# Every engine's list of work newly ordered in all ten steps of a chunked recurrence

**Trace summary.** The page is one execution under the profiler, slowest core; times in us unless marked ns, Lnnn a source line. Parts: engine busy times, 40 slices in busy tenths (PEclk is TensorE's granted clock), DMA queues, the critical chain, the costliest instruction groups (busy, mean ns, idle before and its releaser), DMA issues.

```text
span 464.8 us, 24925 instructions; the slowest of 8 cores (448.7 to 464.8 us)
## 1 busy us (share of the span) xinstructions
PE 387.5 (83%) x11536; PEld 281.7 (61%) x11536; DVE 257.6 (55%) x599; ACT 152.2 (33%) x402; POOL 145.3 (31%) x184
## 2 busy tenths in 40 slices
PE   7785796759889889989998799676889689798975
PEld 5564564646657666766766567555566557575653
DVE  3729766766567486657647753644534342422455
ACT  2083226412542553253243314403034111213222
POOL 1103320623045335416424523225230242220310
PEclk9987679958979999999999769857689967979995
DMA  6950000000000000000000000000000000000000
GB/s 135 301 191 4 1 3 26 4 2 4 4 4 4 4 6 4 4 4 5 4 4 4 3 3 6 4 3 4 1 5 4 4 4 4 4 4 3 3 25 25
DMA packets 6296, 9.64 MB, mean 21 GB/s; under 512 B 1904, under 2 KB 4272, under 8 KB 5936
## 3 DMA queue, kind: packets, MB, share of 16 engines
q1 hardware_dynamic: 6192, 8.05, 6.1%
HBM read 7.52 MB, written 0.52 MB: 17 GB/s over the span
## 4 chain that ended last, share of the span: by engine, by line
PE 72%; issue 8%; DVE 8%; ACT 7%; DVEq 0%; ACTq 0%
PE ps L535 8%; PE ps L412 5%; PE ps L629 5%; PE ps L359 5%; PE ps L435 4%; PE ps L579 4%; PE ps L571 4%; PE ps L468 3%; PE ps L378 3%; PE ps L591 3%; PE ps L598 3%; ACT L899 3%; PE ps L558 3%; PE ps L352 3%; PE ps L549 3%
## 5 line engine op out<-in xcount | busy, mean ns | idle before, releaser
L1263 POOL TENSOR_TENSOR bk<-bk,tot 128x512 f32<-128x512 f32 x40 | 54.3, 1358 | 82.6 <-PE ps L535 82.6
L1268 POOL TENSOR_TENSOR dec<-state,tot_chunk 128x128 f32<-128x128 f32 x63 | 30.8, 489 | 140.2 <-DVE state L1587 140.2
L1587 DVE TENSOR_TENSOR state<-dec,ps 128x128 f32<-128x128 f32 x63 | 18.0, 285 | 61.5 <-PE ps L629 61.1
L535 PE MATMUL ps<-bk,ar 64*32 64x32 f32 x3200 | 42.1, 209 | 7.3 <-issue 4.3
L535 PEld LDWEIGHTS ps<-bk,ar 64*32 64x32 f32 x3200 | 36.9, 121 | 14.6 <-issue 11.9
L900 ACT ACTIVATE pp<-ps 128x64 f32<-128x64 f32 x64 | 14.3, 223 | 94.4 <-PE ps L591 94.0
L1545 DVE TENSOR_TENSOR ar<-ar,tot 128x256 f32<-128x256 f32 (+1 forms) x40 | 32.7, 816 | 18.5 <-PE ps L535 18.5
L1415 DVE SCALAR_TENSOR_TENSOR mtmp<-ps,prm,dx 128x256 f32<-128x256 f32 x72 | 30.3, 477 | 21.6 <-PE ps L412 21.6
L412 PE MATMUL ps<-mixt,w_x_B 32*128 32x256 f32 x144 | 27.1, 504 | 7.0 <-ACT mixt L900 6.7
L900 ACT ACTIVATE zs<-ps 128x64 f32<-128x64 f32 x64 | 14.3, 223 | 52.5 <-PE ps L598 52.5
L1533 DVE COPY_PREDICATED gq<-c_mask_g,ps 128x256 f32<-128x256 int32 (+1 forms) x40 | 25.9, 646 | 9.0 <-PE ps L535 9.0
(11 more groups left out here) (170 smaller groups left out, 828.9 us busy)
## 6 DMA issues: line engine op xcount, KB each, us to landing
x_in<-x SPq DMA_DIRECT2D x6, 256.0 KB, 4.4
w_wi<-w_wi_dram SPq DMA_DIRECT2D x1, 1024.0 KB, 8.6
w_wo<-w_wo_dram SPq DMA_DIRECT2D x1, 1024.0 KB, 11.5
x_own<-x SPq DMA_DIRECT2D x2, 256.0 KB, 6.2
w_lora_B<-w_lora_B_dram SPq DMA_DIRECT2D x1, 512.0 KB, 9.7
out<-xmt SPq DMA_DIRECT2D x4, 128.0 KB, 1.7
w_kW<-w_kW_dram SPq DMA_DIRECT2D x1, 256.0 KB, 4.5
w_vW<-w_vW_dram SPq DMA_DIRECT2D x1, 256.0 KB, 5.0
```

The costliest lines, as they stand in the source:

```text
L535: last = mm(packed(dst, m), a[half(h), q, g, h // 2, t], left(bk[half(h), :, g, h // 2, t], m), start=True, stop=True)
L1263: tt(v, v, d, ALU.mult).then_inc(S("bk_scaled"), 1)
L1268: tt(dec[:, :, :], state[:, :, :], tot_chunk[steps["chain"] % 2][:, g, :, j].unsqueeze(2).to_broadcast([128, 2, N]), ALU.mult).then_inc(S( ...
```

**Timings so far.**

- median of 3 runs: 464.59 us
- profiled execution: its time, its span: 466.57 us, 464.8 us
- TensorE matmul busy (PE): 387.5 us, 83%
- VectorE, ScalarE, GpSimd busy: 257.6, 152.2, 145.3 us
- chain that ended last: PE 72%, issue 8%, DVE 8%, ACT 7%
- mean granted TensorE clock, slowest core: 0.870
- spans of the cores, their clocks: 448.7 to 464.8 us, 0.912 to 0.870

**Task.**

```python
xn = _layernorm(x)
xd = x[None] + dx[None] * (lambdas + einsum(tanh(xm @ x_A), x_B))     # six mixed inputs
v = v_in @ vW.T; r = r_in @ rW.T; g = tanh(g_in @ g_A) @ g_B
w = -softplus(-(w_miu + tanh(w_in @ w_A) @ w_B)) - 0.5
k = k_in @ kW.T + tanh(k_in @ k_A) @ k_B;  k = k / norm(k)
a_gate = sigmoid(a_time + a_in @ a_A @ a_B) * 2.0
def step(S, inp):                                   # per head, S is 64 x 64
    sa = einsum('bhij,bhj->bhi', S, at)
    S = S * dt + sa[..., None] * bt + vt[..., None] * kt
    y = einsum('bhij,bhj->bhi', S, rt)
out = (group_norm(y) + bonus) * g @ oW.T
return x + out * silu(mixture_of_experts(xn))       # 8 experts, top 2
```

**Modification.** All lists of calls are written anew, and three kinds of new freedom come with it: the product of a link that doesn't need the state (`from_values`, formerly the second half of `chain_p`) is issued one link ahead, before the state product rather than after it; `y_before` is split into `y_state` and `y_values`, which may stand apart; and semaphores that counted two halves of a tile in a fixed order become one semaphore for each half. Some waits are now explicit where order gave them before. The amount of products is the same, save `keep_clock` (matmuls whose result isn't used): step 1 has 14 of them where it had 24, and steps 7 and 8 have 4 each. The core of the diff, TensorE's history step shown whole, the other lists cut:

```diff
+            def from_values(chunk):
+                g, j, t = place(chunk)
+                wait(pe, "p_done", chunk)
+                if chunk == 0:
+                    wait(pe, "rows_turned", 0)
+                    wait(pe, "v_done", -1)
+                for h in range(H):
+                    mm(CH[quarter(h), 0:N], gt[...][quarter(h), 0, chunk, :], zv[...][quarter(h), g, j, :],
+                       start=True, stop=False, skip_group_check=True)
             def chain_p(chunk):
-                if chunk == 0:
-                    wait(pe, "inv_added", 0)
-                    wait(pe, "rows_turned", 0)
                 wait(pe, "state_done", chunk)
-                from_state(0, chunk, CH, 0)
-                for h in range(H):
-                    last = mm(CH[quarter(h), 0:N], gt[...], zv[...], start=False, stop=True, skip_group_check=True)
-                last.then_inc(S("p_mm"), 1)
+                from_state(0, chunk, CH, 0, False).then_inc(S("p_mm"), 1)
...
             TensorE, tile(step): one step with chain, rec and front
-                p(0); base(0); sa(0); gram(0); inc(0); mix; p(1); gram(1); sa(1)
-                xmt_(0) [step 2]; base(1); inc(1); miu(0); p(2); gram(2); sa(2)
-                lora; inv_x(1); inc(2); xmt_(1) [step 3]; miu(1); p(3); diff; miu(2) [own]
-                inv_off(1); sa(3); kW(0); inc(3); gram(3); p(4); kW(1); inv_x(2); sa(4)
-                wk_A; inv_off(2); inc(4); gram(4); p(5); wk_B; sa(5); inv_x(3); keys(0)
-                inc(5); a_B; own_r; inv_off(3); p(6); v_(0); sa(6); norm; inv_x(4)
-                own_g_A; inc(6); xt_; inv_off(4); p(7); v_(1); sa(7); keys(1); own_g_B; inc(7); down
+                base(0); p(0); gram(0); values(1); sa(0); inc(0); mix; p(1); gram(1); values(2); sa(1)
+                miu(0); inc(1); p(2); gram(2); values(3); sa(2); base(1); inc(2); xmt_(0) [step 2]
+                miu(1); p(3); lora; down [of the unit before]; values(4); inv_x(1); sa(3); kW(0); kW(1)
+                inc(3); inv_off(1); wk_A; p(4); gram(3); values(5); sa(4); inv_x(2); wk_B; inc(4)
+                inv_off(2); p(5); gram(4); inv_x(3); values(6); sa(5); a_B; inc(5); inv_off(3); p(6)
+                diff; xmt_(1) [step 3]; norm; inv_x(4); values(7); sa(6); keys(0); inv_off(4); inc(6)
+                v_(0); p(7); keys(1); xt_; values(0) of the next tile; sa(7); v_(1); inc(7)
...
             TensorE, own_front (steps 7 and 8), its beginning
-                bonus_(); diag(); p(0); sa(0); gram(0, own); inc(0); mix(True); p(1); gram(1); sa(1); inc(1)
+                behind(diag); keep_clock(1, w["oW"], ZB); behind(bonus_); p(0); gram(0, rec_own)
+                values(1); sa(0); keep_clock(1, w["oW"], FB_); inc(0); mix(True); gram(1, rec_own); p(1)
...
             ScalarE, one step with chain, rec and front
-                p(0); sa(0); pack(0); p(1); sa(1); mixt_e; pack(1); p(2); sa(2)
+                p(0); sa(0); mixt_e; exps(0) [step 2]; p(1); sa(1); pack(0); p(2); sa(2)
...
             VectorE, end of an own step and start of the next
-                bk0(); dg2_(); ar1(); bonus_e(); diag_store()        # then the next step
+                ar1(); keys_normed(); bk0(); dg2_(); new_state(7)    # then the next step:
+                behind(diag_store); shift; scale_ar(0); store(0); new_state(0); ... behind(bonus_e)
...
             diag():
-                wait(pe, "g_stored", LEVELS)
+                wait(pe, "keys0_done", 1)
```

More of the change, by code:

```diff
@@ L295, in _ @@
         def _(pe):
+            now = [0]
             mm = nc.tensor.matmul
@@ L655, in o_ @@
                     last = mm(O_BANKS[u][g][:, C:2 * C], zt[:, g, c, :], w["oW"][:, c, :], start=(c == 0), stop=(c == 1))
[L656 to L671, removed]
+                last.then_inc(S(f"o{g}_mm"), 1)
@@ new lines, in behind, with ahead, history @@
+            def behind(f):
+                begin(now[0] - 1)
+                f()
+                begin(now[0])
+            def ahead(f, chunk):
+                begin(now[0] + 1)
+                f(chunk)
+                begin(now[0])
+            def history(step, front, rec, chain):
+                if step == 1:
+                    keep_clock(6)
+                if step in UNITS:
+                    base(UNITS[step], 0)
+                if chain:
+                    chain_p(0)
+                if rec:
+                    gram(0, False)
+                if chain:
+                    from_values(1)
+                    chain_sa(0)
+                    chain_inc(0)
+                if step == 1:
+                    xt_(0)
+                if step == 1:
+                    keep_clock(4)
+                    wait_loaded(pe, 0)
+                if front:
+                    mix(False)
+                if chain:
+                    chain_p(1)
+                if rec:
+                    gram(1, False)
+                if chain:
+                    from_values(2)
+                    chain_sa(1)
+                if step == 1:
+                    keep_clock(4)
+                    wait_loaded(pe, 1)
+                if front:
+                    miu(0)
+                if chain:
+                    chain_inc(1)
+                    chain_p(2)
+                if rec:
+                    gram(2, False)
+                if chain:
+                    from_values(3)
+                    chain_sa(2)
+                if step in UNITS:
+                    base(UNITS[step], 1)
+                if chain:
+                    chain_inc(2)
+                if step == 2:
+                    xmt_(0)
+                if front:
+                    miu(1)
+                if chain:
+                    chain_p(3)
+                if step in UNITS:
+                    lora(UNITS[step])
+                if step - 1 in UNITS:
+                    down(UNITS[step - 1])
+                if chain:
+                    from_values(4)
+                if rec:
+                    inv_x(1)
+                if chain:
+                    chain_sa(3)
+                if front:
+                    kW(0)
+                    kW(1)
+                if chain:
+                    chain_inc(3)
+                if rec:
+                    inv_off(1)
+                if front:
+                    wk_A()
+                if chain:
+                    chain_p(4)
+                if rec:
+                    gram(3, False)
+                if chain:
+                    from_values(5)
+                    chain_sa(4)
+                if rec:
+                    inv_x(2)
+                if step == 1:
+                    wait_loaded(pe, 2)
+                if front:
+                    wk_B()
+                if chain:
+                    chain_inc(4)
+                if rec:
+                    inv_off(2)
+                if chain:
+                    chain_p(5)
+                if rec:
+                    gram(4, False)
+                    inv_x(3)
+                if chain:
+                    from_values(6)
+                    chain_sa(5)
+                if front:
+                    a_B()
+                if chain:
+                    chain_inc(5)
+                if rec:
+                    inv_off(3)
+                if chain:
+                    chain_p(6)
+                if step in UNITS:
+                    diff(UNITS[step])
+                if step == 3:
+                    xmt_(1)
+                if front:
+                    norm()
+                if rec:
+                    inv_x(4)
+                if chain:
+                    from_values(7)
+                    chain_sa(6)
+                if rec:
+                    keys_to_tokens(0)
+                    inv_off(4)
+                if chain:
+                    chain_inc(6)
+                if front:
+                    v_(0)
+                if len(LN_STEP.get(step, [])) == 2:
+                    xt_(LN_STEP[step][0])
+                if chain:
+                    chain_p(7)
+                if rec:
+                    keys_to_tokens(1)
+                if step in LN_STEP:
+                    xt_(LN_STEP[step][-1])
+                if rec:
+                    ahead(from_values, 0)
+                if chain:
+                    chain_sa(7)
+                if front:
+                    v_(1)
+                if chain:
+                    chain_inc(7)
+                if step == 1:
+                    wait_loaded(pe, 3)
+                    wait_loaded(pe, 4)
+                    pe.wait_ge(zeroed_late, len(ZEROED_LATE))
+                if step in ROUTE_STEP:
+                    route(ROUTE_STEP[step])
@@ new lines, in own_front @@
+            def own_front(step, rec_own):
+                if rec_own:
+                    behind(diag)
+                keep_clock(1, w["oW"], ZB)
+                if rec_own:
+                    behind(bonus_)
+                chain_p(0)
+                gram(0, rec_own)
+                from_values(1)
+                chain_sa(0)
```

(226 more changed lines are left out.)

1135 lines of the change are left out of this document (570 added, 565 removed).

**After the run.** The kernel now needs 2.6% more time.

The changed kernel takes 474.88 us (median of 4 runs, 472.88 to 476.58), the kernel before, run beside it, 463.76 us (median of 4). The ratio is 1.026, with a 95% interval of 1.0188 to 1.0332: slower, where faster was forecast, and outside the range of 433 to 462 us. (Ratios, and the two times that are given for "The start put right", leave out runs in which one die ran at a lower clock than the other.)

What follows compares the result with a forecast made beforehand. The prediction took TensorE to bound the kernel, nearly full in its middle. From 464.6 us it took 9 us net for gaps and 8 us for the clock, giving about 448 us, with a range of 433 to 462 us.

Steps and rivals of the forecast that it cites:

- The gaps to be removed: TensorE's waits for VectorE and ScalarE, at three named places and inside the links: 12 us taken off.
- routing mask: Transposes of the masked routing values wait 7.5 us for VectorE; placed later in steps 2 and 3, 6 us go.
- tanh of the mixing: Mixing products wait 6.7 us for a tanh on ScalarE, now ahead of other copies; table load stays, 3 us go.
- bonus: The bonus product waits 3.5 us for VectorE; diag now goes first, which hides 1 us.
- those inside the links: Waits inside the links, 4.3 us for the copy of p and smaller ones, lose 2 us.
- New gaps of 3 us over all steps: Places losing their filler, chain_inc(0) right behind chain_sa(0) and chain_p(2) right behind chain_inc(1), cost 3 us over all steps.
- the middle: From 160 to 200 us TensorE is busy 37.14 of 40 us at clock 1.00, so the order can win little.
- Its own sentence on the other side: Engines' lists meet at more places, new gaps drop the middle's clock: about 472 us; slower by over 1% had 0.09.
- a higher clock in the last 215 us: Fewer gaps keep the clock up: of an estimated 31 us lost to the low level, a quarter returns, 8 us.

Runs made afterwards that it cites:

- The start put right: Changed kernel with step 1's statistics of tiles 1 and 6 back behind the mixing of tile 0, their square roots behind the first tanh products: 468.03 and 466.87 us.
- the first try at the start: Changed kernel with only the statistics of tile 1 moved behind the normalising of tile 0 in VectorE's list of step 1: 473.66 us, ratio 1.0185.

**Why the prediction was wrong.**

**The main cause.** The new order of TensorE's work needs its instructions faster than they come. Means over the eight cores of the profiled runs: the span grew by 9.7 us, while TensorE's idle time without a releaser (the profile's "issue": it waits for nothing that the profile shows) grew from 24 to 46 us, its waits for others fell by 4.0 us and its busy time fell by 9.0 us. That idle time is a wait for instructions: all 302 pauses of this kind over 0.4 us stand at number 187 or 188 of a block of 256 of TensorE's instructions, and each ends 2.2 to 3.0 us after a packet of 256 instructions began to move. The prediction gave this no term, though the page of before showed it: 8% of the chain was "issue", and rows of 3 to 5 us without a releaser stood beside those that were summed.

Fewer instructions turn the result round. With the 32 small products each of v_ and keys_to_tokens replaced by two large ones of nearly the same TensorE time, which leaves out the arrangement of v and of the keys, the changed kernel went from 474.88 to 438.77 us and the kernel before only from 466.5 to 457.48 us. So the merging is worth about 27 us more in the new lists than in the old ones (36 against 9), and with half of the idle time without a releaser gone (46 to 23 us) the new lists are 19 us ahead of the old ones.

**The gaps to be removed: right, and larger than forecast.** The prediction took 12 us off TensorE's waits: 10 off three of them (routing mask, tanh of the mixing, bonus) and 2 off those inside the links. In the slowest cores the three went from 17.7 us to 2.4 us. Over all cores, TensorE's waits for others fell by 12.4 us from step 3 on, but those of steps 1 and 2 grew by 8.4 us. From step 7 to the end the changed kernel is 13.8 us shorter. With the lists of steps 1 to 6 as before and those of 7 to 10 new, the kernel took 454.05 us, 2.65% less than before (ratio 0.9735, 0.9687 to 0.9783): that gain is real and stands by itself.

**New gaps of 3 us over all steps: the step that failed.** What the new order would cost was put at 3 us, for places that lose their filler, and pauses without a releaser were put at nothing; they grew by 22 us. The loss shows most in the middle, which the prediction read, at a busy share of 93% and a clock of 1.00, as a stretch where little can be won. It didn't ask what could be lost there, nor what the new list of step 1 does to the start. Steps 4 to 6 went from 116.5 to 135.6 us: 7.6 us of idle time without a releaser, 3.9 us of waits, and 7.5 us because the clock went from 0.99 to 0.88. Its own sentence on the other side had the fall of the clock in the middle and gave 472 us for it. That number is close to what came in part by luck: the sentence named one engine's item holding up another's link and links without filler, not the supply of instructions, and slower by over 1% had a chance of 0.09. Such waits do precede some falls of the clock (in the kernel with few instructions, four waits of together 2.5 us within 7 us, then 5 us at 1.2 GHz), so that is part of it. How the 7.5 us that the clock cost divide between supply and waits is not settled: with few instructions the changed kernel won 8.3 us in these steps and its clock there rose only to 0.91, and the kernel before won 4.0 us.

**The clock: returned at one end, lost in the middle.** The prediction gave 8 us back from a higher clock in the last 215 us (from a busy time of 174 us; it is 177 us by the trace, which changes little). From step 7 to the end the busy time fell by 14.4 us for nearly the same products, at a clock of 0.90 where it was 0.83, so more came back than was forecast. But the reason given, fewer gaps, doesn't hold as it stands: TensorE's idle time in these steps is as long as before (33.5 us, then 33.8 us). Waits for others fell from 20.2 to 9.2 us and pauses without a releaser grew from 13.2 to 24.5 us. Why the clock is higher all the same was not tested. Steps 4 to 6 lost 7.5 us to the lower clock.

The Trainium skill, "TensorE: Matmul & The Clock Gate", section "What's actually happening", says that the clock is set by how busy the array has been of late and has only two levels. The traces agree: the granted clock of all cores, before and after, is 0.5 or 1.0 in every record, and 5 us at 0.50 to 0.55 follow stretches in which TensorE was busy for 2.79 or 3.44 of 5 us.

**The start: missed.** Two lines of VectorE's list in step 1 were in the diff, the statistics of tile 1 ahead of the normalising of tile 0. The load of tile 1 lands at about 15 us, so the first mixing product moved from 9.9 to 21.2 us in the slowest cores, and the first state update came 6.5 us later. With these statistics (and those of tile 6) back behind the mixing, the kernel took 468.03 and 466.87 us, some 7 us less than the changed kernel, and the first state update came at 81.5 us instead of 91.9. Moving only the statistics of tile 1 past the normalising left 473.66 us, as the mixing inputs still waited behind them.

**Tried and without effect, or worse.** Full products back between the parts of the first three links: 473.98 us. The second half of TensorE's list of early steps back near its old order, the other engines' lists new: 490.46 us, with TensorE's waits for other engines in steps 4 to 6 up from 6.2 to 22.0 us. With both of these and the first try at the start together: 493.54 us.

**What to carry to other kernels.**

Count instructions as a resource of the engine, beside its busy time: where TensorE runs many 32-row and 64-row products, look at idle time without a releaser, at the number of instructions between such gaps and at the place of each in a block of 256; if the number is constant or a multiple of one block and the place is always the same, the engine is short of instructions, and what an order wins at semaphore waits is in part lost again unless it spreads the small products or merges them. An order in which TensorE is nearly full at the full clock is worth guarding: price what a new list can lose there, not only what it can win where waits are. Lists of several engines are one schedule, to be changed step by step on all engines together; and in a start that runs against loads, nothing that needs a later load may stand ahead of the first chain of work.

**What the runs showed of the hardware.**

- TensorE's instructions come in packets of about 16.4 KB, 256 instructions of 64 bytes. Where two pauses for them are one block apart, the median distance over the eight cores of the changed kernel is 3.7 us, and no two packets begin less than 3.2 us apart: about 70 instructions a microsecond. Step 5 of the kernel before used 63 a microsecond on average (1235 matmuls and as many weight loads in 39.07 us), so it was already near that rate, while a gram uses 64 matmuls and 64 loads in 0.7 us.
- The pauses were up to 2.6 us long in the changed kernel and could fall into the middle of a group that no semaphore holds. Those of over 0.4 us stood always at the same place of a block of 256 instructions, and 30 of their positions were the same on all eight cores.
- Idle time and clock don't go together by amount alone. In steps 4 to 6, 11.5 us more of idle time came with 7.5 us more of busy time for the same products; from step 7 to the end, the same idle time in all (33.5 and 33.8 us) came with 14.4 us less of busy time. What about the pauses makes the difference was not isolated.
